# An attention layer in hyperbolic space: blocks of TensorE work in halves, and dots beside the norm chain of the last unit

## The chip, the cores and the metric

The kernel runs on one core of one Trainium2 chip. The metric is the device time of one launch in microseconds (us). The engines of the core are TensorE (PE; weight loads are shown as PEld), VectorE (DVE), ScalarE (ACT), GpSimd (POOL) and SyncE (SP). Each works through its own list of instructions in order, and they wait for each other by semaphores.

## The reference

`x` has 2 batches of 1024 tokens with 256 features, `cond` one row a batch. The layer works in the Poincare ball: `logmap0` and `expmap0` scale a row by a function of its norm, and `mobius_add` adds two rows with factors from their norms and their dot product.

```python
def plin(x, w, b):
    return expmap0(logmap0(x) @ w + b)
...
ada = t_emb @ w_ada + b_ada
sh_msa, sc_msa, g_msa, sh_mlp, sc_mlp, g_mlp = jnp.split(ada, 6, axis=-1)
xn = layer_norm(logmap0(x))
xm = expmap0(xn * (1 + sc_msa) + sh_msa)
q = _to_heads(plin(xm, w_q, b_q))
k = _to_heads(plin(xm, w_k, b_k))
v = _to_heads(plin(xm, w_v, b_v))
...
scores = jnp.einsum('bhqd,bhkd->bhqk', qt, kt) / math.sqrt(HD)
attn = jax.nn.softmax(scores, axis=-1)
out_h = expmap0(jnp.einsum('bhqk,bhkd->bhqd', attn, vt))
attn_out = plin(_from_heads(out_h), w_o, b_o)
attn_t = g_msa * logmap0(attn_out)
x = mobius_add(residual, expmap0(attn_t))
...
ff = plin(plin(xm, w_f1, b_f1), w_f2, b_f2)
ff_t = g_mlp * logmap0(ff)
return mobius_add(residual, expmap0(ff_t))
```

The result is x plus what the layer returns. There are 16 heads of 16 features.

## The kernel before

**Chunks and units.** The 2048 tokens are 16 tiles of 128 rows. A chunk is two tiles (8 chunks, numbers 0 to 7; 4 to 7 are batch 1). For each chunk VectorE makes the modulated rows u, TensorE transposes them (`uT.n`) and multiplies them by the joined weights: `za.n` gives queries and keys of the chunk's first tile (512 columns), `zb.n` those of its second, `zv.n` the values of both (256 columns each). VectorE scales the results, ScalarE squares them (`split`), VectorE works out norms of heads and writes fp16 high and low parts (`parts`), and SP's queue turns them into `qT` and `kT` by transposing DMAs. A wait for the transposes of key tile 6, say, is a wait for `kT.6`.

**Attention.** A group is 4 heads by 512 queries, 8 groups in all. A group has 8 key tiles, and each key tile has two steps, numbered 0 to 255 over all (`exp`): TensorE writes scores for two heads twice (L883), ScalarE takes the exponential of 128x1024 scores (L709). After both steps of a key tile TensorE sums probabilities by values (`sums`, L899, a "|" in the table). Three pairs of PSUM banks hold scores; other TensorE work borrows such a pair (or the bank of sums that is not in use, for the blocks in `IN_SPARE`), and `bank_plan` (L232) works out from the order who waits for whose drained bank. A drained bank is told by `bank_free`.

**Units.** Four tiles make a unit (0 to 3). When its four groups of heads are done (`heads`), TensorE multiplies by w_o (`y.n`, two tiles each; in the last unit `y.6` to `y.9`, one tile each), VectorE and POOL do the norms and factors of the first Moebius addition (`mid`), the layer norm, and the modulated rows u2. The two feed-forward products are folded into one matrix F (`ffF`) and one quadratic form G (`ffG`), which gives the norm in between; `foldT`, `foldF`, `foldP`, `foldB` prepare them early. `u2T` transposes u2, `end` and `end_tanh` finish the unit.

**The order of the work** is written out by hand. `PE_AT` (L129) tells what TensorE does ahead of step 0 (HEAD) and behind the scores of each step; `ACT_AT` the same for ScalarE's exponentials; `DVE_ORDER`, `POOL_ORDER` and `SP_ORDER` are plain lists. `BUSY_BEFORE_Y` and `BUSY_BEFORE_U2T` are numbers of matmuls without a use (L787), which keep TensorE busy ahead of `y.6` and `u2T.6`.

**The last unit** (`last_unit`, L1029) has nothing beside it. VectorE reads each row block of y (`y_row`), takes dots, runs the chain of `mid` and `mid_tanh`, and then interleaves the layer norm's chain of 4-element steps with long row operations: `step(ins, beside)` issues a chain instruction, then the long one, and waits for the first alone. In the second half `u2_dot` (L1138), the copy of `u2T.7` (L1144), the other dots and the chain `u2_norm` follow each other, then the dots with G's result, `end`, the rows of the result, four more dots and `end_norm`. ScalarE squares the rows (L717 to 724), makes a_ times x (L728), squares u2 with the copy of `u2T.6` between the second and the third square (L735 to 739), and squares the result's rows (L741 to 745). Its first squares write their unused output over u2, so they wait for the store of unit 2 (L717).

## Time and profile before

| | |
|---|---|
| median of 3 runs | 402.24 us (402.2 to 403.71) |
| the profiled execution | 400.6 us |
| its span, first to last instruction | 398.8 us |
| mean granted TensorE clock | 0.963 |
| busy: PE, DVE, ACT, POOL | 347.8, 310.2, 288.2, 75.6 us |
| exponentials (L709), 256 of 128x1024 | 247.2 us busy, 1045 ns each |
| sums (L899), 1024 matmuls | 131.8 us busy |
| scores (L883), 512 matmuls | 84.7 us busy |
| first score, last exponential's end, last sum's end | 55.7, 340.1, 341.2 us |

Busy time and idle time are by engine. A line can be that of a helper: L772 is every product of TensorE, L1441, L1445, L1446 and L1449 are VectorE's and POOL's elementwise forms. The idle time in square brackets stands ahead of the instruction, with what ended it. Parts of one row "x8" follow each other without a pause. The ends of matmuls are modelled, so starts are safer than ends. The projections and the output rows and the feed-forward of units 0 to 2 lie between 56 and 341 us, beside the attention; the last unit lies behind.

### The profile page before, as it was taken

What the parts mean: (1) busy time and instruction counts of PE and PEld (TensorE: products, weight loads), DVE (VectorE), ACT (ScalarE), POOL (GpSimd) and SP (SyncE); (2) the same over time, 40 slices, a digit from 0 to 9 for tenths busy, and PEclk for the clock granted to TensorE, in tenths of its full rate; (3) what the DMA queues carried; (4) which work ended last, traced back from release to release, by engine and by line L of the source; (5) the groups of instructions that cost most, each with busy time, mean ns of one, the idle gap of its engine ahead of it and who ended that gap; (6) DMA issues with size and microseconds to landing.
All of it is one profiled execution on the core that took longest, in us unless ns stands there. A gap on an engine that the chain in (4) does not pass through costs nothing.

```text
span 398.8 us, 6475 instructions
## 1 busy us (share of the span) xinstructions
PE 347.8 (87%) x2144; PEld 134.2 (34%) x2144; DVE 310.2 (78%) x1076; ACT 288.2 (72%) x408; POOL 75.6 (19%) x201
## 2 busy tenths in 40 slices
PE   8999999989989999999989989999998989632750
PEld 5356665113222342234412211441411262211540
DVE  4879979964878878998897839677848867779796
ACT  1252348999997969979899999979999949141231
POOL 2032202221010002323215040233131242200000
PEclk9999999999999999999999999999999999965985
DMA  8940550550060520400007100000100000000001
GB/s 282 366 158 7 98 107 2 107 105 2 0 107 1 101 8 2 87 19 2 0 2 99 61 2 1 2 2 0 54 1 2 0 1 2 39 14 2 0 0 53
DMA packets 37779, 18.91 MB, mean 47 GB/s; under 512 B 34545, under 2 KB 34801, under 8 KB 37490
## 3 DMA queue, kind: packets, MB, share of 16 engines
...
q8 instruction: 17, 0.28, 0.3%
...
## 4 chain that ended last, share of the span: by engine, by line
PE 43%; DVE 23%; ACT 22%; issue 9%; POOL 1%; DVEq 0%; POOLq 0%; ACTq 0%
ACT probs L709 15%; PE acc_ps L899 8%; PE acc_ps L772 8%; PE sc_ps L772 7%; ACT w_sb L709 6%; PE sc_ps L883 6%; DVE small L1449 3%; PE sc_ps L804 3%; DVE small L1441 3%; DVE proj L1449 2%; PE sc_ps L795 2%; PE sc_ps L827 2%; PE sc_ps L787 2%; DVE qT L1449 2%; PE sc_ps L800 2%
## 5 line engine op out<-in xcount | busy, mean ns | idle before, releaser
L709 ACT ACTIVATE probs<-sc_ps 128x1024 f32<-128x1024 f32 x192 | 183.6, 1045 | 12.0 <-PE sc_ps L883 11.2
L899 PE MATMUL acc_ps<-probs,v 128*17 128x512 f32 x768 | 98.2, 597 | 0.6 <-ACT probs L709 0.2
L883 PE MATMUL sc_ps<-qT,kT 64*128 64x512 f16 x512 | 84.7, 383 | 12.9 <-ACT probs L709 8.0
L709 ACT ACTIVATE w_sb<-sc_ps 128x1024 f32<-128x1024 f32 x64 | 63.6, 1048 | 12.2 <-PE sc_ps L883 11.9
L883 PEld LDWEIGHTS sc_ps<-qT,kT 64*128 64x128 f16 x512 | 20.0, 93 | 122.3 <-ACT probs L709 74.1
L1441 POOL TENSOR_TENSOR small<-small 128x4 f32<-128x4 f32 (+2 forms) x113 | 45.5, 412 | 58.8 <-DVE small L1441 33.1
L1445 POOL TENSOR_SCALAR small<-small 128x4 f32<-128x4 f32 (+3 forms) x40 | 10.9, 272 | 157.7 <-DVE small L943 69.5
L899 PE MATMUL acc_ps<-w_sb,v 128*17 128x512 f32 x256 | 33.6, 597 | 0.5 <-ACT w_sb L709 0.5
L1449 DVE SCALAR_TENSOR_TENSOR small<-small 128x4 f32<-128x4 f32 (+3 forms) x156 | 29.7, 194 | 4.9
L899 PEld LDWEIGHTS acc_ps<-probs,v 128*17 128x17 f32 x768 | 15.0, 95 | 36.7 <-issue 28.9
L772 PE MATMUL acc_ps<-wqkv_sb,proj 128*128 128x512 f32 (+1 forms) x64 | 24.9, 524 | 1.2 <-ACT proj L651 0.8
L1441 DVE TENSOR_TENSOR small<-small 128x4 f32<-128x4 f32 (+2 forms) x128 | 21.0, 175 | 3.4
L787 PE MATMUL sc_ps<-qT,kT 128*128 128x512 f16 x34 | 9.2, 432 | 13.9 <-DVE lay L1449 13.9
L772 PE MATMUL sc_ps<-wqkv_sb,proj 128*128 128x256 f32 (+1 forms) x64 | 21.1, 467 | 0.0
L1449 DVE SCALAR_TENSOR_TENSOR proj<-acc_ps,small,bqkv_sb 128x512 f32<-128x512 f32 (+1 forms) x16 | 10.0, 646 | 12.5 <-PE acc_ps L772 6.7
L1441 POOL TENSOR_TENSOR v<-proj,small 128x256 f32<-128x256 f32 x8 | 9.7, 1229 | 43.2 <-DVE small L1449 43.2
L1293 DVE STREAM_TRANSPOSE attn<-acc_ps 128x512 f32<-128x512 f32 x16 | 11.4, 711 | 6.2 <-PE acc_ps L899 6.0
L1025 DVE RECIPROCAL small<-small 128x4 f32<-128x4 f32 x8 | 1.4, 171 | 17.7 <-POOL small L1445 17.6
L943 DVE CUSTOM_DVE_ANT_0 mods<-qT 128x256 f32<-128x256 f32 x36 | 14.3, 422 | 1.0 <-DVE small L943 0.3
L772 PEld LDWEIGHTS acc_ps<-wqkv_sb,proj 128*128 128x128 f32 x64 | 11.3, 189 | 10.8 <-issue 9.4
L772 PEld LDWEIGHTS sc_ps<-wqkv_sb,proj 128*128 128x128 f32 x64 | 11.7, 190 | 6.5 <-issue 5.1
L645 ACT ACTIVATE qT<-lay 128x256 f32<-128x256 f32 x16 | 6.5, 436 | 10.1 <-DVE lay L1449 10.1
...
## 6 DMA issues: line engine op xcount, KB each, us to landing
...
```

Source lines behind the costliest of these rows:

```text
L709: act.activation(probs_at[kt % RING][:, 2 * (n % 2):2 * (n % 2) + 2], sc_ps[:, SLOT[n]], ACT.Exp, scale=1.0 / math.sqrt(HD)).then_inc(prob ...
L772: mm = pe.matmul(o, lhs(k), rhs(k), start=(k == 0), stop=(k == KD - 1))
L787: pe.matmul(bank, kT[:, B - 1, 0, 0:P], qT[:, B - 1, 0, 0:QW], start=True, stop=True)
L795: pe.matmul(bank[:, 0:D], identf[:].bitcast(F16)[:, 0:P], identf[:].bitcast(F16), start=True, stop=True)
L804: mm = pe.matmul(bank, cond_sb[:, k, n // 3:n // 3 + 1].to_broadcast([P, P]), ada_sb[:, k, part], start=False, stop=(k == KD - 1))
L883: mm = pe.matmul(sc_ps[:, SLOT[n], j], kT[rows, b, 2 * hg + n % 2, P * kt:P * (kt + 1)], qT[rows, b, 2 * hg + n % 2, QW * qh:QW * (qh + 1) ...
L899: mm = pe.matmul(acc_ps[32 * j:32 * j + HD + 1, g % 2], v1[:, TB * b + kt, HG * hg + j], probs_at[n % RING][:, j], start=(kt == 0), stop=( ...
L943: return dve.tensor_tensor_reduce(junk, a, a, 1.0, 0.0, ALU.mult, ALU.add, total)
L1293: dve.transpose(by_query, acc_ps[:, n % 2]).then_inc(bank_free[n % 2], 1)
L1441: return self.eng.tensor_tensor(o, a, b, op)
L1445: return self.eng.tensor_scalar(o, a, s1, None, op1)
L1449: return self.eng.scalar_tensor_tensor(o, a, s, b, op1, op2)
```

## The change

It does four things. (1) The blocks `za`, `zv`, `zb`, and `y`, `ffG`, `ffF` of units 0 to 2 are written as two entries of the table, `za.n` and `za_.n` and so on, each 256 columns of the bank; the second signals the bank as full, and scores or sums may stand between. `bank_plan` keeps the pair held until `HOLD` steps after the second half. (2) All orders are written anew: in the head `ada.5` comes ahead of `za.1`, `foldT.1` to `foldT.3` behind `zb.1`, `foldP.0` behind the first score; `kT.6` and `kT.7` go ahead of `qT.6`. `IN_SPARE` changes, so that `y.6` and `y.8` share a bank where `y.7` and `y.8` did, and `ffF.6` takes `ffG.7`'s bank where it took `ffG.6`'s. (3) In the last unit ScalarE's first squares write their unused output into `mods` of batch 0 and don't wait for the store; the copy of `u2T.6` follows all four squares; the filling matmuls ahead of `u2T.6` are 40 in place of 24 and wait for `a_ready` in place of `centred_ready`. (4) `clip_beside` issues the first steps of the norm chain with dots between them: `u2_dot` 1 to 3 beside the steps of `u2_norm`, and the end's dots 2 and 3 beside the steps of `end_norm`.

```diff
-BUSY_BEFORE_Y, BUSY_BEFORE_U2T, BUSY_BEFORE_ADA = 10, 24, 40
+HALVED = {"za": TILES // CH, "zv": TILES // CH, "zb": TILES // CH, "y": 2 * LU, "ffG": 2 * LU, "ffF": 2 * LU}
+BUSY_BEFORE_Y, BUSY_BEFORE_U2T, BUSY_BEFORE_ADA = 10, 40, 40
...
-    HEAD: "ada.0 ada.1 ada.2 ada.3 uT.0 za.0 zv.0 zb.0 uT.1 foldT.0 ada.4 foldT.1 za.1 foldT.2 foldT.3 zv.1"
-        " zb.1 foldF.0 uT.2 ada.5 za.2 zv.2 zb.2 uT.3 foldP.0",
-    1: "foldF.1", 4: "| za.3", 6: "zv.3", 8: "zb.3 |", 10: "|", 12: "|", 14: "| |", 17: "|", 18: "|",
-    20: "| foldB.0", 21: "|", 24: "|", 27: "| |", 29: "| uT.4", 31: "|", 33: "za.4", 35: "zv.4", 37: "zb.4 |",
-    40: "| |", 42: "|", 44: "| |", 48: "| |", 51: "| uT.5", 54: "za.5 zv.5", 55: "zb.5", 56: "| |", 58: "|",
-    60: "|", 63: "|", 65: "| |", 66: "|", 68: "|", 69: "uT.6", 70: "y.0 y.1", 72: "|", 74: "| |", 77: "za.6 zv.6",
-    79: "zb.6", 81: "| |", 83: "| |", 85: "|", 88: "| |", 90: "|", 93: "|", 95: "| uT.7", 96: "|", 97: "|",
-    101: "za.7", 102: "zv.7 zb.7", 104: "| |", 106: "| | u2T.0 u2T.1", 107: "|", 108: "ffG.0", 109: "ffG.1",
-    110: "|", 113: "ffF.0", 115: "| |", 117: "ffF.1", 119: "|", 122: "| |", 125: "|", 128: "|", 130: "|", 131: "|",
-    133: "|", 134: "|", 135: "| |", 137: "|", 139: "y.2", 141: "y.3", 143: "|", 144: "|", 147: "|", 149: "|",
...
-    173: "|", 175: "|", 177: "u2T.2 |", 179: "u2T.3 ffG.2 ffG.3", 181: "ffF.2 ffF.3", 183: "|", 184: "|",
-    187: "| |", 189: "|", 191: "|", 193: "| |", 197: "| |", 199: "|", 202: "y.4", 204: "y.5", 206: "|", 208: "| |",
...
-    233: "|", 237: "|", 239: "|", 240: "u2T.4 u2T.5", 241: "ffG.4 ffG.5 ffF.4 ffF.5", 242: "|", 246: "| |",
...
-    255: "| | | y.6 y.7 y.8 y.9 u2T.6 u2T.7 ffG.6 ffG.7 ffF.6 ffF.7",
+    HEAD: "ada.0 ada.1 ada.2 ada.3 uT.0 za.0 za_.0 zv.0 zv_.0 zb.0 zb_.0 uT.1 ada.4 ada.5 foldT.0 za.1 za_.1"
+        " zv.1 zv_.1 zb.1 zb_.1 uT.2 foldT.1 foldT.2 za.2 foldT.3 za_.2 zv.2 zv_.2 foldF.0 zb.2 zb_.2 uT.3",
+    0: "foldP.0", 2: "foldF.1", 5: "za.3 za_.3 zv.3 zv_.3", 7: "zb.3 zb_.3", 8: "| |", 11: "|", 12: "|", 15: "| |",
+    17: "|", 18: "|", 20: "|", 22: "foldB.0", 23: "|", 24: "|", 26: "|", 27: "|", 28: "uT.4", 29: "|",
+    32: "za.4 za_.4", 34: "zv.4 zv_.4", 35: "zb.4 zb_.4", 37: "| |", 40: "| |", 42: "|", 44: "| |", 47: "| |",
+    49: "uT.5 |", 52: "za.5 za_.5 zv.5", 54: "zv_.5", 55: "zb.5 zb_.5", 57: "| |", 59: "| |", 61: "|", 63: "| |",
+    65: "|", 67: "|", 69: "y.0 y_.0 y.1 y_.1 uT.6", 71: "|", 73: "| |", 76: "za.6 za_.6 zv.6 zv_.6",
+    78: "zb.6 zb_.6", 80: "| |", 83: "| |", 85: "|", 87: "|", 88: "|", 91: "| |", 93: "| uT.7", 97: "| |",
+    99: "za.7", 101: "za_.7 zv.7 zv_.7 zb.7", 102: "zb_.7", 104: "| |", 107: "| |", 108: "u2T.0 u2T.1", 109: "|",
+    110: "ffG.0 ffG_.0 ffG.1 ffG_.1", 112: "| |", 113: "ffF.0", 116: "ffF_.0 ffF.1 ffF_.1", 117: "|", 120: "| |",
...
+    140: "y_.2 y.3", 142: "y_.3", 143: "|", 145: "|", 148: "| |", 151: "| |", 155: "| |", 158: "| |", 162: "|",
...
+    179: "u2T.3 ffG.2 ffG_.2 ffG.3 ffG_.3", 181: "ffF.2 ffF_.2 ffF.3 ffF_.3", 183: "|", 185: "|", 187: "|",
+    189: "| |", 191: "|", 194: "| |", 197: "| |", 199: "y.4", 201: "y_.4 y.5", 202: "|", 204: "y_.5", 205: "|",
...
+    231: "| |", 234: "|", 235: "|", 237: "|", 238: "|", 240: "u2T.4 |",
+    241: "u2T.5 ffG.4 ffG_.4 ffG.5 ffG_.5 ffF.4 ffF_.4 ffF.5 ffF_.5",
...
+    255: "| | | | y.6 y.7 y.8 y.9 u2T.6 u2T.7 ffG.6 ffG.7 ffF.6 ffF.7",
 }
 ACT_AT = {
-    HEAD: "ada.0 ada.1 u_first.0 uT.0 u_rest.0 split.0 uT.1 foldT.0 foldT.1 foldT.2 foldT.3 ada.2 ada.3 split.1"
-        " uT.2 ada.4 foldF.0 ada.5 uT.3",
-    1: "split.2 foldP.0 foldF.1", 8: "split.3", 21: "foldB.0", 33: "u_sq.4", 37: "split.4", 51: "u_sq.5",
...
+    HEAD: "ada.0 ada.1 ada.2 u_first.0 uT.0 u_rest.0 ada.3 split.0 uT.1 ada.4 ada.5 foldT.0 split.1 uT.2"
+        " foldT.1 foldT.2 foldT.3 foldF.0",
+    0: "uT.3 split.2", 2: "foldP.0 foldF.1", 7: "split.3", 22: "foldB.0", 32: "u_sq.4", 35: "split.4", 52: "u_sq.5",
...
 SP_ORDER = (
-    "qT.0 qT.1 kT.0 kT.1 qT.2 qT.3 kT.2 kT.3 kT.4 kT.5 qT.4 qT.5 qT.6 kT.6 kT.7 qT.7 qT.8 qT.9 kT.8 kT.9"
...
+    "kT.0 qT.0 kT.1 qT.1 qT.2 qT.3 kT.2 kT.3 kT.4 kT.5 qT.4 qT.5 kT.6 kT.7 qT.6 qT.7 qT.8 qT.9 kT.8 kT.9"
...
-    "ada.0 ada.1 ada.2 ada.4 ada.5 ffF.0 ffF.2 ffF.5 ffG.4 foldF.0 foldF.1 foldT.1 foldT.3 u2T.2 u2T.3"
-    " u2T.7 uT.1 uT.2 uT.5 uT.6 y.2 y.4 y.7 y.8 za.2 za.3 za.4 za.5 za.6 za.7 zb.0 zb.4 zb.6 zv.1"))
+    "ada.3 ffF.0 ffF.2 ffF.5 ffF.6 ffG.4 ffG.7 foldB.0 foldF.0 foldF.1 u2T.2 u2T.3 u2T.4 u2T.6 uT.0 uT.4"
+    " uT.5 uT.6 uT.7 y.0 y.2 y.4 y.6 y.8 za.0 za.1 za.3 za.4 za.5 za.6 za.7 zb.6 zv.2"))
...
                 elif kind == "last_unit":
 
-                    act.wait_ge(stored, 16 * n)
                     for t in range(UT):
                         drained(act, "y", 2 * n + t)
                         square(y_sb[:, t], gz[:, t], s1[:, t:t + 1])
                         act.wait_ge(gy_ready, 2 * n + t + 1)
-                        square(x1[:, t], u2[:, t], s2[:, t:t + 1]).then_inc(ysq_ready, 1)
+                        square(x1[:, t], mods[:, 0, G1 + t], s2[:, t:t + 1]).then_inc(ysq_ready, 1)
                     act.wait_ge(norm_ready, 2 * n + 1)
...
                     u2_square(0)
                     u2_square(1)
-                    copy(tTs[n][:, 0:2].rearrange("p t k m -> p (t k m)"), "u2T", 2 * n)
                     u2_square(2)
                     u2_square(3)
+                    copy(tTs[n][:, 0:2].rearrange("p t k m -> p (t k m)"), "u2T", 2 * n)
...
+            def taken(key, n):
+
+                return banks[BANK_USE[key, n][0]], bank_full[BANK_USE[key, n][0]]
+
+            def project(bank, half, t, part):
+
+                return product(bank[:, D * half:D * (half + 1)], lambda k: uT[:, t, k],
+                               lambda k: wqkv_sb[:, k, D * part:D * (part + 1)])
...
-                    product(bank, lambda k: uT[:, 0, k], lambda k: wqkv_sb[:, k, 0:2 * D]).then_inc(filled, 1)
+                    project(bank, 0, 0, 0)
+                elif kind == "za_":
+                    bank, filled = taken("za", n)
+                    project(bank, 1, 0, 1).then_inc(filled, 1)
                 elif kind == "zv":
                     bank, filled = take("zv", n)
-                    for t in range(CH):
-                        mm = product(bank[:, D * t:D * (t + 1)], lambda k: uT[:, t, k],
-                                     lambda k: wqkv_sb[:, k, 2 * D:3 * D])
-                    mm.then_inc(filled, 1)
+                    project(bank, 0, 0, 2)
+                elif kind == "zv_":
+                    bank, filled = taken("zv", n)
+                    project(bank, 1, 1, 2).then_inc(filled, 1)
                 elif kind == "zb":
                     bank, filled = take("zb", n)
...
                     bank, filled = take(kind, n)
                     if n == 2 * LU:
-                        pe.wait_ge(centred_ready, UT * (n // 2 + 1))
+                        pe.wait_ge(a_ready, 2 * LU + 1)
                         keep_busy(bank, BUSY_BEFORE_U2T)
...
+                def clip_beside(r, n2, t, first, second, third):
+
+                    step(ts(n2, n2, EPS2, ALU.max), first)
+                    step(ts(r.bitcast(I32), n2.bitcast(I32), -0.5, ALU.mult, float(0x5F1FFFF9), ALU.add), second)
+                    step(tt(t, r, r, ALU.mult), third)
+                    link(stt(t, t, -RSQRT[1], n2, ALU.mult, ALU.mult))
+                    link(stt(r, t, RSQRT[0], r, ALU.add, ALU.mult))
+                    link(tt(t, r, r, ALU.mult))
+                    link(stt(t, t, 64 / 9, n2, ALU.mult, ALU.mult))
+                    link(stt(t, t, -10 / 3, t, ALU.add, ALU.mult))
+                    link(stt(r, t, 5.0, r, ALU.add, ALU.mult))
+
                 u2_dot(0)
                 bank, freed = full(dve, "u2T", 2 * n + 1)
                 dve.tensor_copy(tTs[n][:, 2:4].rearrange("p t k m -> p (t k m)"), bank).then_inc(freed, 1)
-                u2_dot(1)
-                u2_dot(2)
-                u2_dot(3, dots_ready)
-                token_step(work, "u2_norm", n)
+                dve.wait_ge(u2sq_ready, UT * (n + 1))
+                clip_beside(r2, usq2, clip2_t, lambda: u2_dot(1), lambda: u2_dot(2), lambda: u2_dot(3, dots_ready))
+                link(ts(r2, r2, A, ALU.mult, 1.0, ALU.min))
+                dve.wait_ge(dots_ready, 3 * n + 2)
...
-                for t in range(UT):
+                def z_dot(t, done=None):
                     dve.wait_ge(gy_ready, 2 * n + UT + t + 1)
-                    dot(gz[:, t], x1[:, t], s3[:, t:t + 1], dots_ready if t == UT - 1 else None)
-                token_step(work, "end_norm", n)
+                    dot(gz[:, t], x1[:, t], s3[:, t:t + 1], done)
+
+                z_dot(0)
+                z_dot(1)
+                dve.wait_ge(ysq_ready, UT * (2 * n + 2))
+                clip_beside(rs12, s12, ts12, lambda: z_dot(2), lambda: z_dot(3, dots_ready), None)
+                mark(ts(r_, r_, A, ALU.mult, 1.0, ALU.min))
+                link(tt(n_, s2, r_s2, ALU.mult))
+                tt(tanh_in, n_, r_, ALU.mult).then_inc(norm_ready, 1)
                 token_step(work, "end_tanh", n)
```

Left out are the lines of the tables that hold sums alone, the new `VectorE` order (it has `uT.4` ahead of `heads.0`, `y.0` and `y.1` ahead of `uT.6`, `heads.6` behind the squares of unit 0's end), and the same rewriting of `zb`, `y`, `ffG` and `ffF` into halves by `out_rows`, `form` and `forward`.

## Rows read from the trace of the kernel before

**Rows 1.** Busy time by stretch: us, PE, PEld, DVE, ACT, POOL, clock, DMA, GB/s
```profile
sum 285.00, PE 270.27 PEld 88.31 DVE 217.67 ACT 259.01 POOL 62.70; mean PE 90.09 PEld 29.44 DVE 72.56 ACT 86.34 POOL 20.90
...
358.00:366.00 8.00, 0.00 (x1) 0.04 (x2) 7.73 (x46) 1.70 (x4) 0.00 (x0) 0.50 0.00 1
```
The first is the sum of the stretches from 56 to 341.

**Rows 2.** What ScalarE's exponentials (L709) sat idle for: us, times
```profile
  PE sc_ps L883: 23.1, 26
```

**Rows 3.** Timeline of ScalarE: start, us, line, operation, count, idle before
```profile
121.28 1.02 ACT L709 ACTIVATE w_sb<-sc_ps 128x1024 f32<-128x1024 f32 x1 [1.21 <-PE sc_ps L883]
...
326.00 1.02 ACT L709 ACTIVATE probs<-sc_ps 128x1024 f32<-128x1024 f32 x1 [4.20 <-PE sc_ps L883]
```

**Rows 4.** Timeline of TensorE: products in the head, and one beside scores
```profile
34.02 1.89 PE L772 MATMUL acc_ps<-wqkv_sb,proj 128*128 128x256 f32 x8
35.75 1.88 PE L772 MATMUL sc_ps<-wqkv_sb,proj 128*128 128x512 f32 x4
...
63.39 1.98 PE L772 MATMUL acc_ps<-wqkv_sb,proj 128*128 128x512 f32 x4
```

**Rows 5.** TensorE and SP around the first score, and transposes to landing
```profile
53.46 1.07 PE L838 MATMUL sc_ps<-w_sb,small 128*32 128x256 f32 x16
...
55.68 0.61 PE L883 MATMUL sc_ps<-qT,kT 64*128 64x512 f16 x4 [0.29 <-issue]
...
86.19 0.39 PE L883 MATMUL sc_ps<-qT,kT 64*128 64x512 f16 x2 [1.56 <-DMA kT<-parts]
...
50.72 2.61 SPq L582 DMA_TRANSPOSE qT<-parts  x2
...
qT<-parts SPq DMA_TRANSPOSE x16, 3.3
```

**Rows 6.** Timeline of all engines, 347 to 350 us: y of the last unit
```profile
347.17 0.42 DVE L1449 SCALAR_TENSOR_TENSOR qT<-sc_ps,bo_sb 128x256 f32<-128x256 f32 x1
...
347.97 0.41 DVE L1449 SCALAR_TENSOR_TENSOR qT<-acc_ps,bo_sb 128x256 f32<-128x256 f32 x1
...
348.44 1.95 PE L772 MATMUL acc_ps<-wo_sb,attn 128*128 128x256 f32 x4 [2.88 <-DVE qT L1449]
...
349.81 0.42 ACT L645 ACTIVATE lay<-qT 128x256 f32<-128x256 f32 x1 [9.58 <-DMA out_x<-lay]
```

**Rows 7.** Timeline of the last unit, 358 to 374 us: fillers, u2, its transposes
```profile
358.27 1.70 ACT L728 ACTIVATE qT<-x_sb,small 128x256 f32<-128x256 f32 x4 [2.15 <-DVE small L1441]
...
366.00 6.85 PE L787 MATMUL sc_ps<-qT,kT 128*128 128x512 f16 x24 [13.90 <-DVE lay L1449]
372.68 0.60 PE L780 MATMUL sc_ps<-identf,lay 128*128 128x128 f32 x4
...
368.94 3.41 PEld L787 LDWEIGHTS sc_ps<-qT,kT 128*128 128x128 f16 x16 [0.28 <-issue]
...
369.53 1.67 DVE L1449 SCALAR_TENSOR_TENSOR lay<-lay,small,mods 128x256 f32<-128x256 f32 x4
...
373.76 0.69 DVE L1144 COPY v<-acc_ps 128x512 f32<-128x512 f32 x1 [2.21 <-PE acc_ps L780]
```

**Rows 8.** Timeline of VectorE: chain steps beside long operations, dots and steps alone
```profile
359.95 0.42 DVE L1085 BATCH_NORM_STATS2 small<-qT 128x6 f32<-128x256 f32 x1
360.28 0.14 DVE L1449 SCALAR_TENSOR_TENSOR small<-small 128x4 f32<-128x4 f32 x1
...
374.37 0.42 DVE L1037 CUSTOM_DVE_ANT_0 mods<-lay,fg_row 128x256 f32<-128x256 f32 x1
...
375.40 0.16 DVE L1445 TENSOR_SCALAR small<-small 128x4 f32<-128x4 f32 x1
375.60 0.17 DVE L1446 TENSOR_SCALAR small<-small 128x4 int32<-128x4 int32 x1
```

**Rows 9.** TensorE's last products and VectorE's first row that reads them
```profile
378.95 5.38 PE L772 MATMUL sc_ps<-fg,v 128*128 128x256 f32 x16 [2.04 <-DVE small L1037]
...
384.02 0.48 DVE L1449 SCALAR_TENSOR_TENSOR qT<-sc_ps,small,lay 128x256 f32<-128x256 f32 x1
```

More of the change, by code:

```diff
@@ L171 @@
 SP_ORDER = (
[L172 to L173 removed]
+    "kT.0 qT.0 kT.1 qT.1 qT.2 qT.3 kT.2 kT.3 kT.4 kT.5 qT.4 qT.5 kT.6 kT.7 qT.6 qT.7 qT.8 qT.9 kT.8 kT.9"
+    " qT.10 kT.10 kT.11 qT.11 qT.12 qT.13 kT.12 kT.13 kT.14 kT.15 qT.14 qT.15 end_tanh.0 end_tanh.1"
     " end_tanh.2 last_unit.3")
@@ L282, in bank_plan @@
             filled[bank] += 1
+        elif kind.endswith("_") and exps:
+            base = kind[:-1]
+            name, member = PAIRS.get(base, (base, None))
+            pair = (name, n if member is not None else n // 2)
+            if pair in holder:
+                until[holder.index(pair)] = exps + HOLD
     return use, before, slot_of
@@ L773, in product, with out_rows, forward, form @@
                 return mm
+            def taken(key, n):
[3 more added lines that the diff above has]
+                               lambda k: wqkv_sb[:, k, D * part:D * (part + 1)])
+            def out_rows(bank, half, tile):
+                return product(bank[:, D * half:D * (half + 1)], lambda k: attnT[:, k, P * tile:P * (tile + 1)],
+                               lambda k: wo_sb[:, k])
+            def forward(bank, half, n):
+                rows = tTs[n // 2][:, 2 * (n % 2) + half]
+                return product(bank[:, D * half:D * (half + 1)], lambda k: rows[:, k], lambda k: fg[:, k, 0:D])
+            def form(bank, half, n):
+                rows = tTs[n // 2][:, 2 * (n % 2) + half]
+                pe.matmul(bank[:, D * half:D * (half + 1)], rows[:, 0], fg[:, 0, D:], start=True, stop=False)
+                return pe.matmul(bank[:, D * half + P:D * (half + 1)], rows[:, 1], fg[:, 1, D + P:],
+                                 start=False, stop=True)
             def turn(bank, tiles):
@@ L927, in _ @@
                     bank, filled = take(kind, n)
-                    rows = tTs[n // 2][:, 2 * (n % 2):2 * (n % 2) + 2]
-                    for t in range(2):
-                        if kind == "ffF":
-                            mm = product(bank[:, D * t:D * (t + 1)], lambda k: rows[:, t, k], lambda k: fg[:, k, 0:D])
-                        else:
-                            pe.matmul(bank[:, D * t:D * (t + 1)], rows[:, t, 0], fg[:, 0, D:], start=True, stop=False)
-                            mm = pe.matmul(bank[:, D * t + P:D * (t + 1)], rows[:, t, 1], fg[:, 1, D + P:],
-                                           start=False, stop=True)
-                    mm.then_inc(filled, 1)
+                    step = forward if kind == "ffF" else form
+                    step(bank, 0, n)
+                    if not has_half(kind, n):
+                        step(bank, 1, n).then_inc(filled, 1)
+                elif kind in ("ffG_", "ffF_"):
+                    bank, filled = taken(kind[:-1], n)
+                    step = forward if kind == "ffF_" else form
+                    step(bank, 1, n).then_inc(filled, 1)
         @block.vector
```

23 lines of the change are left out of this document (16 added, 7 removed), and 21 rows, old and new, of tables (ACT_AT, DVE_ORDER, PE_AT).

## The prediction

> **What bounds the kernel now.** First the busy time by stretch, then who waits for whom, then the order of time. Between the first score (56) and the last sum (341) TensorE is busy 270.3 of 285 us and ScalarE 259.0 [rows 1]. Neither is the clear bound: ScalarE's exponentials stood idle for scores 23.1 us, in 26 places [rows 2]. The longest single ones follow blocks of other TensorE work with no score in between: 1.21 us behind za.5 and zv.5, and 4.20 us behind the feed-forward of unit 2 [rows 3]. Behind 341 comes the last unit, 58 us in which three engines hand single steps to each other, and TensorE's granted clock is 0.50 in the stretch from 358 to 366 [rows 1]. There nearly every microsecond is on the path.
>
> **Splitting alone.** The 16 blocks za and zb (two for each of 8 chunks; two k each, and each fp32 matmul is two instructions) turn from 64 instructions of 512 columns into 128 of 256. In the trace four of 512 took 1.88 us and eight of 256 took 1.89 [rows 4]: I take 0. A four of 512 ahead of other shapes took up to 1.98, so the spread leaves at most 0.1 us a block, 1.6 in all, on either side. zv, y, ffG and ffF only lose the sum's place between their halves; their instructions stay. By the Trainium skill (TensorEngine Tiling (Array Packing), Instruction Overhead) each matmul carries about 60 cycles; that speaks against the change, and by it the sum would be worse by 64 times 25 ns, 1.6 us. The equal durations speak against it. It is rival 4.
>
> **Order of the middle.** Halves that really have a score between them are few: zv.5, za.7, zb.7, ffF.0, y.2 to y.5. I went through the blocks one by one by the time of a half, 1.89 / 2 = 0.95 us [rows 4]. Gains: za.5 to zv.5 falls from four halves to three, so its 1.21 us of idleness [rows 3] falls by 0.9; y.2 to y.5 leave blocks of two halves at most with shorter waits, 0.9 in all. Losses: uT.6 now stands right behind y.0 and y.1 (+0.5), ffG.0 and ffG.1 stand together, and ffF_.0 with ffF.1 (+0.3), u2T.5 moves into the block that costs 4.20 us (+0.4). za.6 to zb.6, za.7 to zb.7, ffG.2 to ffF.3 and the rest of the long block stay as long. The sum is -0.6 us. The number of changes between scores, sums and the rest is 253 before and 252 after, so nothing comes from there. All of this lies on two nearly full engines; the ends for the middle are +2 (every gain is eaten by the other engine) and -4 (a sixth of the 23.1 us goes). I take -0.9, since kT.6 (next part) helps too.
>
> **Head.** ada.5 moves ahead of za.1, foldT.1 to foldT.3 behind it, and foldP.0 (from 53.46 to 55.4, 1.9 us) behind the first score. The first score needs the queries of tile 3. Their transposes are issued from 50.72, the second 1.3 later, and land 3.3 behind the issue, so at 55.3; the score ran at 55.68 [rows 5]. VectorE's chain into parts.1 (over by 50.7, when SP issues) does not get shorter, so the score cannot come earlier by more than 0.4 us, and foldP.0's 1.9 us come on top of the attention's first stage instead of hiding in the wait. Ends: 1.9 lost, or 0.5 won (all of it lies beside ScalarE's work, and the first score comes 0.4 sooner). In return kT.6 goes to SP's queue ahead of qT.6, one transpose (1.3 us) sooner, and the only wait of scores for a transpose, 1.56 us at 86.19 [rows 5], goes or is passed late. The moves on SP cost nothing otherwise: qT.6 is needed only by the second query half. split.2 on ScalarE now stands behind one exponential instead of two, and za.3 to zb.3 end about as late. I take +0.9 for the head.
>
> **Last unit, y.** y.7 and y.8 share a bank, so y.8 waits for VectorE's row 1 (347.97 + 0.41); after the change y.8 shares with y.6 and waits for row 0 (347.17 + 0.42) [rows 6]. That is 0.8 us earlier, and y.8, y.9, rows 2 and 3 and the norm follow in line: -0.8. If y.8 and y.9 ran at the full clock (y.8 took 1.95 us) half of each, up to 0.9 us, would go; not counted, but in the range. ScalarE's squares no longer wait for the store of unit 2 (9.58 us idle [rows 6]). That wait is off the path: its backlog is gone before row 3 arrives. Worth 0, at most 0.2.
>
> **Last unit, second half.** The clock fillers (24 matmuls) start when all rows are centred, at 366.00, and run 6.85 us, so that u2T.6 starts at 372.68. But its rows are ready near 370.4 (four rows from 369.53 in 1.67) [rows 7]. After the change 40 fillers start with a_, near 358.3 (ScalarE's copies that wait for the same semaphore start at 358.27). Seven of 24 ran at 0.43 each before the clock rose (from 366.0 to 368.94), the others at 0.213 (16 loads in 3.41) [rows 7]: 7 x 0.43 + 33 x 0.215 = 10.1 us, end at 368.4. Up to 16 slow ones fit before 370.4. So u2T.6 starts with its rows at 370.45, u2T.7 with rows 2 and 3 at 371.2, and ends near 371.85. ScalarE squares rows 2 and 3 ahead of the copy of u2T.6 and is done with them at 371.85 too. VectorE copies u2T.7 at 371.9 instead of 373.76 [rows 7]: -1.86. Next late is ffG. It can start at 372.5; four tiles of two instructions with 256 columns (0.236 each [rows 4]) and two with 128 are an estimated 2.8 us, so it ends at 375.3, and VectorE wants it at 375.7.
>
> The dots beside the chain: three dots took 1.03 us (374.37 to 375.40), a chain step 0.20 (375.40 to 375.60) [rows 8]. Where a long operation stands beside a step already, the step costs 0.07 and the long one 0.33 (359.95 to 360.28 [rows 8]); with a dot, 0.42 for both instead of 0.545. Three pairs give -0.37, and two pairs in the end's norm -0.25. The Trainium skill (VectorE: DVE Perf Modes, The DRAIN you can't avoid) says that the next operation does not start until the pipe is empty, semaphore or not; then the pairs would give nothing, and the sum be 0.6 us higher, still within the forecast. The rows show a step followed by a long operation 0.07 us later, which speaks against that.
>
> ffF.6 waits for ffG.7's bank instead of ffG.6's, 0.9 us later against VectorE. It started at 378.95 and all 16 ran 5.38; VectorE reads the first rows at 384.02 [rows 9]. From 379.9 the first half ends by 383.4 even at the slow clock: costs 0; if all ran slow, 1.1.
>
> **Sum.** -0.8 - 1.86 - 0.37 - 0.25 = -3.3 for the last unit, +0.9 head, -0.9 middle: -3.3. The profiled execution has 400.6 us (span 398.8, 1.8 around it) and gives 397.3; the median of the runs is 402.24, 1.6 higher. Against that: 399.0.
>
> **Rivals.**
> 1. The middle really gains: many short ends of the 23.1 us idleness close. For it: TensorE stood idle for 14.7 of 285 us, so there is room. Against: the long blocks keep their length. 3 us more: 396.0.
> 2. The early and middle stages give back: foldP.0's 1.9 us in full, the middle 0 to +0.5. For it: two engines at 91 and 95%. -3.3 + 1.9 + 0.5: 401.3.
> 3. The slower end: the fillers are the bound. Nothing wakes the clock early, because they start in a stretch that stood at 0.50 [rows 1]. At 0.43 each, 40 need 17.2 us, end at 375.5 instead of 372.85, and u2T.6 and u2T.7 take about 0.9 each at that clock: VectorE's copy at 377.3, +3.5; ffF slow, +0.6; less 0.8 and 0.6: +2.7 for the unit, 404.9. It decides from the 17th slow filler on. Against: the clock rose after 3 us of the same fillers.
> 4. The 64 more instructions have a fixed price each. By the spread of the rows, 0.1 us a block [rows 4], and with TensorE as the bound all of it shows: 1.6 us more, 400.6. For it: TensorE is 95% busy. Against: 1.89 stands beside 1.88. (This is what the Trainium skill's instruction overhead would do.)
> 5. The change doesn't separate anything (most halves stand together), so the middle is exactly 0 and the head +0.9: 399.9. It is nearly the forecast.
>
> **Chances.** Forecast with rival 5: 0.52, its own range 397.5 to 400.5; rival 1: 0.18; rival 2: 0.20; rival 3: 0.06; rival 4: 0.04. A measurement tells 0.5%, 2.0 us, from no change. Below 400.2 lie rival 1 and most of the forecast: 0.66. Above 404.25 lies rival 3 with a bad middle: 0.07. The rest, 0.27, is within. The range goes from rival 1 (396.0) to just past rival 2 (401.8).
>
> **What would show it.** In the profile after: u2T.6 within 0.2 us of row 1's end and no TensorE work between the fillers and it; VectorE's copy of u2T.7 0.7 us behind its last row; steps 0.42 us apart with dots between; y.8 1.2 us behind row 0's start; ScalarE without the 9.58; the stretch from the last sum to the end shorter by 3.3. First score at 55.3 to 55.8; the score of key tile 6 without a wait; last exponential 0 to 1 us from where it was. Wrong would make it: fillers still running when the rows are ready; ScalarE's idleness before scores under 19 or over 26 us; a new wait for ffF.6.

## The result, and the profile after

The kernel with the change takes 396.15 us (median of 4 runs, 395.61 to 396.63), the one before beside it 402.22 (4 runs, 400.38 to 403.71): ratio 0.9851, 95% interval 0.9808 to 0.9894. It is faster, by 6 us as the medians stand. In the later comparisons the kernel before had medians of 400.74, 401.35 and 400.94 us, and the profiled executions are 400.6 and 396.06, so the change itself is worth 4.5 to 5.2 us.

The two profiled executions put 0.8 of the span's 4.8 us ahead of the last sum's end (341.23 before, 340.43 after) and 4.0 behind it (57.57 and 53.57). First the busy time by stretch (us, then PE, PEld, DVE, ACT, POOL, clock, DMA, GB/s) of the changed kernel:

```profile
56.00:341.00 285.00, 270.89 (x1907) 97.05 (x1900) 217.46 (x706) 259.33 (x321) 61.52 (x177) 1.00 0.14 28
...
358.00:366.00 8.00, 8.00 (x35) 3.38 (x33) 7.45 (x46) 0.00 (x0) 0.00 (x0) 0.92 0.00 1
```

From the first score to the last sum only TensorE's weight loads differ much from [rows 1] (97.05 against 88.31; nothing else by more than 1.2 us). The stretch from 358 to 366, in which TensorE stood still at half its clock, is now full of fillers, at 0.92. What ScalarE's exponentials sat idle for (us, times), 23.1 in 26 before [rows 2]:

```profile
  PE sc_ps L929: 21.9, 23
```

The timeline of the first score, of y in the last unit and of its second half (start, us, engine, line, operation, count, idle before):

```profile
55.34 0.39 PE L929 MATMUL sc_ps<-qT,kT 64*128 64x512 f16 x2 [0.66 <-DMA qT<-parts]
...
346.83 0.42 ACT L660 ACTIVATE lay<-qT 128x256 f32<-128x256 f32 x1 [7.56 <-DVE qT L1518]
...
346.85 1.13 PE L786 MATMUL acc_ps<-wo_sb,attn 128*128 128x256 f32 x4 [2.09 <-DVE qT L1518]
...
347.81 1.03 PE L786 MATMUL sc_ps<-wo_sb,attn 128*128 128x256 f32 x4
...
350.93 0.17 DVE L1514 TENSOR_SCALAR small<-small 128x8 f32<-128x8 f32 x1
...
355.69 0.58 PE L827 MATMUL acc_ps<-qT,kT 128*128 128x512 f16 x1 [6.85 <-DVE small L1510]
...
366.85 1.68 DVE L1518 SCALAR_TENSOR_TENSOR lay<-lay,small,mods 128x256 f32<-128x256 f32 x4
367.78 0.66 PE L820 MATMUL acc_ps<-identf,lay 128*128 128x128 f32 x4 [1.51 <-DVE lay L1518]
...
369.33 0.69 DVE L1203 COPY v<-sc_ps 128x512 f32<-128x512 f32 x1 [0.47 <-PE sc_ps L820]
369.61 1.22 PE L811 MATMUL sc_ps<-fg,v 128*128 128x256 f32 x2 [0.31 <-ACT v L666]
...
370.01 0.42 DVE L1084 CUSTOM_DVE_ANT_0 mods<-lay,fg_row 128x256 f32<-128x256 f32 x1
...
370.35 0.17 DVE L1515 TENSOR_SCALAR small<-small 128x4 int32<-128x4 int32 x1
370.42 0.42 DVE L1084 CUSTOM_DVE_ANT_0 mods<-lay,fg_row 128x256 f32<-128x256 f32 x1
...
370.84 0.42 DVE L1084 CUSTOM_DVE_ANT_0 mods<-lay,fg_row 128x256 f32<-128x256 f32 x1
...
374.28 0.42 DVE L1084 CUSTOM_DVE_ANT_0 mods<-lay,acc_ps 128x256 f32<-128x256 f32 x1 [0.27 <-PE acc_ps L812]
```

Read against [rows 6 to 8]: y.8 takes 1.13 us and not 1.95, ScalarE's squares start with VectorE's row 0, and the chain of `mid` starts 10.50 us behind the last sum (350.93 less 340.43) instead of 12.40 (before, it starts at 353.63, and the last sum ends at 341.23). The fillers are over before u2T.6's rows are ready: TensorE waits for VectorE (1.51), and the copy of u2T.7 comes 0.8 us behind the last row. Dots stand 0.42 us apart with a chain step between them; without one they stood 0.34 apart (three in 1.03 us, [rows 8]), and a step alone took 0.20. New is a wait of 0.27 us for ffG.

### The profile page after: what moved, and what is told of

Its sections match the earlier page's. It is cut to its first block, busy times and chain, and to the rows that moved or that the text cites. A ratio compares the mean times of both kernels' runs of the same rounds, so it can differ in the third digit from the quotient of the medians.

```text
span 394.0 us, 6633 instructions
## 1 busy us (share of the span) xinstructions
PE 348.1 (88%) x2224; PEld 146.2 (37%) x2224; DVE 309.0 (78%) x1076; ACT 288.5 (73%) x408; POOL 76.5 (19%) x201
## 4 chain that ended last, share of the span: by engine, by line
PE 40%; DVE 27%; ACT 18%; issue 7%; DMA 3%; POOL 2%; SPq 1%; ACTq 0%; DVEq 0%; POOLq 0%
PE acc_ps L945 13%; ACT probs L724 12%; PE sc_ps L929 8%; PE sc_ps L786 6%; PE acc_ps L786 6%; DVE small L1518 4%; ACT w_sb L724 4%; DVE small L1510 3%; DVE lay L1518 2%; DVE qT L1518 2%; DMA qT<-parts 2%; PE sc_ps L844 2%; DVE proj L1518 2%; DVE small L1307 2%; DVE parts L1337 2%
## 5 line engine op out<-in xcount | busy, mean ns | idle before, releaser
L945 PE MATMUL acc_ps<-probs,v 128*17 128x512 f32 x768 | 96.7, 596 | 0.4 <-ACT probs L724 0.3
L1510 POOL TENSOR_TENSOR small<-small 128x4 f32<-128x4 f32 (+2 forms) x113 | 43.9, 398 | 52.4 <-DVE small L1510 34.8
L1514 POOL TENSOR_SCALAR small<-small 128x4 f32<-128x4 f32 (+3 forms) x40 | 14.3, 357 | 162.8 <-DVE small L990 68.0
L786 PE MATMUL acc_ps<-wqkv_sb,proj 128*128 128x256 f32 x96 | 23.4, 388 | 1.3 <-ACT proj L666 1.1
L786 PE MATMUL sc_ps<-wqkv_sb,proj 128*128 128x256 f32 x96 | 23.5, 386 | 0.0
L786 PEld LDWEIGHTS acc_ps<-wqkv_sb,proj 128*128 128x128 f32 x96 | 17.3, 190 | 6.5 <-issue 3.6
L786 PEld LDWEIGHTS sc_ps<-wqkv_sb,proj 128*128 128x128 f32 x96 | 17.7, 190 | 4.1 <-issue 1.5
L827 PE MATMUL acc_ps<-qT,kT 128*128 128x512 f16 x50 | 12.9, 421 | 6.9 <-DVE small L1510 6.9
L1518 DVE SCALAR_TENSOR_TENSOR proj<-acc_ps,small,bqkv_sb 128x512 f32<-128x512 f32 (+1 forms) x15 | 9.1, 638 | 11.6 <-POOL small L1515 9.3
```

What stands on the lines that cost most here:

```text
L786: mm = pe.matmul(o, lhs(k), rhs(k), start=(k == 0), stop=(k == KD - 1))
L827: pe.matmul(bank, kT[:, B - 1, 0, 0:P], qT[:, B - 1, 0, 0:QW], start=True, stop=True)
L945: mm = pe.matmul(acc_ps[32 * j:32 * j + HD + 1, g % 2], v1[:, TB * b + kt, HG * hg + j], probs_at[n % RING][:, j], start=(kt == 0), stop=( ...
L1510: return self.eng.tensor_tensor(o, a, b, op)
L1514: return self.eng.tensor_scalar(o, a, s1, None, op1)
L1518: return self.eng.scalar_tensor_tensor(o, a, s, b, op1, op2)
```

## The experiments

All times are medians. Where less than 1 us matters, the profiled executions are compared, and in them the start of every sixth exponential. By that clock the changed kernel is 1.1 to 1.7 us behind the one before at steps 6 to 18 and 3.75 behind at step 36, 1.4 behind at step 102, 0.7 ahead at 114 and about 1.0 ahead from 210 to the end.

**x1_tail: the last unit alone.** The kernel before, its orders kept, with only this (cut):

```diff
-BUSY_BEFORE_Y, BUSY_BEFORE_U2T, BUSY_BEFORE_ADA = 10, 24, 40
+BUSY_BEFORE_Y, BUSY_BEFORE_U2T, BUSY_BEFORE_ADA = 10, 40, 40
-                        pe.wait_ge(centred_ready, UT * (n // 2 + 1))
+                        pe.wait_ge(a_ready, 2 * LU + 1)
-                    act.wait_ge(stored, 16 * n)
...
```

> The kernel before with the last unit of the changed kernel alone (banks of y.6 and y.8, no wait for the store, order of the squares, 40 fillers behind a_, dots beside the chain), all orders ahead of it as before. Theory (the two profiles are right: the last unit gives 4.0 us, what lies ahead 0.8): span behind the last sum 53.6 us instead of 57.6, end of the last sum unchanged at 341.2, time 4.0 us under before, 398.2. Rival (the median moved 6.1 us, so what lies ahead of the last unit gives 2 us or more and the profile of before was a lucky one): still about 398, and the middle alone then shows the other 2. Rival 2 (y.8 and y.9 at the full clock was luck of the clock's phase): 3.1 us under before.

397.33 us (395.62 to 399.62, 6 runs) against 400.74: ratio 0.9909 (0.988 to 0.9937), 3.4 to 3.6 us less. The last unit carries most of the gain: from the last sum's end to the end of the span it takes 53.5 us, as in the changed kernel. The profiled execution of this run is the slowest of the six and shows what spreads the runs of this kernel. Timeline of TensorE, then windows:

```profile
57.36 0.61 PE L882 MATMUL sc_ps<-qT,kT 64*128 64x512 f16 x4 [1.84 <-DMA qT<-parts]
57.90 4.54 PE L826 MATMUL acc_ps<-w_sb,v 128*128 128x256 f32 x12
```

```profile
60.00:62.00 2.00, 2.00 (x7) 1.56 (x6) 1.41 (x2) 2.00 (x4) 0.00 (x0) 0.50 0.00 0
```

The queries' transposes landed late, TensorE waited for them, and its clock then went to half: the last sum ended at 344.3, 3 us later than before, without any change in that part.

**x2_middle: orders and halves alone.** The changed kernel with the last unit as before (the full edit of x1_tail, reversed).

> The changed kernel with the last unit as it was: new orders and halves alone. Theory: 0.8 us under before (401.4), last sum's end near 340.4, tail 57.6. Rival: 2 us or more under before (400.2 or less) with the same profile of the last unit, since the median moved 1.5 us more than the profiled executions did.

400.24 us (12 runs), ratio 0.9985 (0.9972 to 0.9998): 0.5 us less, with the last sum ended at 340.7. Head and middle together are worth 0.5 to 0.8 us.

**x3_together: the eight separated places joined.** The changed kernel, with zv.5, za.7, zb.7, ffF.0 and y.2 to y.5 each without a score between its halves:

```diff
-52: "za.5 za_.5 zv.5", 54: "zv_.5",
+52: "za.5 za_.5 zv.5 zv_.5",
-199: "y.4", 201: "y_.4 y.5", 202: "|", 204: "y_.5",
+199: "y.4 y_.4", 201: "y.5 y_.5", 202: "|",
...
```

> The changed kernel with the nine pairs of halves that have a score between them put together again (zv.5, za.7, zb.7, ffF.0, y.2, y.3, y.4, y.5), every other place as changed. Theory (the split places give little): within 0.7 us of the changed kernel, ScalarE's idleness before scores 22 to 23 us. Rival (scores between halves are what shortens the middle): 1.5 us or more over the changed kernel, idleness over 23.5 us.

400.78 us (12 runs), ratio 0.9996 (0.9984 to 1.0008): 4.6 us more than the changed kernel, so that the total is that of the kernel before although the gain of the last unit is still in it. The last sum ends at 344.9, 4.5 later than in the changed kernel and 3.7 later than before. (What was expected speaks of nine pairs; it lists eight, and eight were joined.) My theory, that so few splits are worth little, fell. ScalarE's idleness before scores is 26.0 us where the changed kernel has 21.9: nearly all of the loss. The exponentials fall behind for good at steps 54, 102, 114, 144, 204 and 210, by 0.5 to 0.9 each, 4.5 in all. Step 54, first the changed kernel, then this one:

```profile
120.33 1.13 PE L786 MATMUL sc_ps<-wqkv_sb,proj 128*128 128x256 f32 x4
121.39 0.39 PE L929 MATMUL sc_ps<-qT,kT 64*128 64x512 f16 x2
```

```profile
120.84 0.61 PE L929 MATMUL sc_ps<-qT,kT 64*128 64x512 f16 x4
122.35 0.39 PE L929 MATMUL sc_ps<-qT,kT 64*128 64x512 f16 x2 [0.91 <-ACT probs L724]
```

With zv_.5 done already, TensorE has two scores to give and then waits 0.91 us for ScalarE to free a bank. With zv_.5 kept back, that wait is filled. So a split does two things: the score comes one half sooner, and the other half is work for the time in which no bank is free. At this place `bank_plan` gives the scores the same banks in both kernels. At scores 105 and 106, 144 to 146 and 205 to 208 it does not, since a joined block is held for a shorter time, so the losses at 144 and 204 may not be those of the split alone.

**z1_oldsplit: the same eight splits in the old orders.** The kernel before with halves (cut):

```diff
-202: "y.4", 204: "y.5", 206: "|",
+202: "y.4", 203: "y_.4", 204: "y.5", 205: "y_.5", 206: "|",
...
```

> The kernel before, with its own orders, due times and last unit, in which the blocks are halves and scores stand between them at the same eight places as in the changed kernel: zv.5, za.7, zb.7, ffF.0, y.2, y.3, y.4, y.5. With the new orders, joining these eight places again cost 4.6 to 4.9 us. Theory A (a split is worth what TensorE would idle for a score bank behind it, and the old orders have such places too): 2 to 4.5 us faster than before. Theory B (the new orders were drawn up around the splits and moved work into the places where the halves now give room; the old orders did not need it): within 1 us of before. Telling: the starts of the exponentials behind steps 54, 102, 114, 144 and 204, each 0.5 to 0.9 us earlier by A, unchanged by B.

406.34 us (6 runs) against 400.94, ratio 1.0133 (1.0104 to 1.0161): 5.4 slower. Neither theory gave that. The profile names two costs (0.8 us of the profiled span is late transposes, as in x1_tail). First what ended the idle time of the exponentials, then TensorE at step 40 and ScalarE between steps 204 and 210:

```profile
  PE sc_ps L927: 22.8, 26
  PE acc_ps L943: 4.1, 4
```

```profile
105.49 0.39 PE L927 MATMUL sc_ps<-qT,kT 64*128 64x512 f16 x2 [1.11 <-ACT w_sb L721]
...
291.04 1.94 ACT L721 ACTIVATE w_sb<-sc_ps 128x1024 f32<-128x1024 f32 x2 [1.43 <-PE acc_ps L943]
```

At 291.04 ScalarE waits for sums: with a half in each gap between scores no sum gets in, and the buffers of probabilities run full. Such waits were 0.7 us before and are 4.1 here, in four places; at 291.04 they put the exponentials back by 0.8. At 105.49 the place has no separated halves at all. There the bank plan is the cause: it holds a pair until `HOLD` steps behind the second half, and it does so even for zb_.4, whose own bank lies elsewhere. So score 39, which took the banks of score 33 and zv.4 before, now takes those of score 37, and score 40 those of score 38, whose exponential ScalarE has only begun: 1.11 us. The wait for the sums that follows there (0.64 us ahead of exponential 40) comes of it, as the sums stand behind the late score. The plan differs in this way at five places (39, 81, 106, 145, 208), and around them some 2.6 of the 4.3 us arise that this kernel loses behind its first score. Worked out without the longer hold, the plan is that of the kernel before, score by score. So this run changes two things at once, the splits and the hold; what the eight splits alone would do in the old orders is not shown, as no run has them without the hold. The new orders lie so that the same two rules cost less.

**x4_whole: fewer instructions.** The changed kernel, but za with za_ and zb with zb_ are one product of 512 columns wherever they stand together.

```diff
-project(bank, 0, 0, 0)
+product(bank, lambda k: uT[:, 0, k], lambda k: wqkv_sb[:, k, 0:2 * D]).then_inc(filled, 1)
```

> The changed kernel with za and zb written as one product of 512 columns wherever both halves stand together (14 of 16 blocks), so 56 matmuls and weight loads fewer. Theory (a matmul of 256 columns costs half of one of 512): within 0.5 us of the changed kernel, the four or eight matmuls 1.88 to 1.99 us. Rival (a fixed price for each matmul, 25 ns): 1.4 us faster than the changed kernel.

395.92 us (6 runs), ratio 0.9891 (0.9861 to 0.9922), and every exponential within 0.2 us of the changed kernel's. Rival 4 is refuted: 56 matmuls fewer with the same columns give nothing that shows, where a price of 25 ns each would have given 1.4 us.

**y4_more: five more places for a score.** In the changed kernel a score goes between the halves of y.1, of zv.6 and of ffF.3, and in unit 2 one goes ahead of ffF.4 and one between ffF.4 and ffF.5, which stay whole; the sum of step 243 follows them.

```diff
-76: "za.6 za_.6 zv.6 zv_.6",
+76: "za.6 za_.6 zv.6", 77: "zv_.6",
...
```

> The changed kernel with five more places where a score stands between halves: behind y.1's first half, zv.6's, ffF.3's, and in unit 2 ahead of ffF.4 and between ffF.4 and ffF.5. Theory (x3_together: each place is worth 0.5 to 0.95 us where ScalarE starves): 3 to 4 us faster than the changed kernel, ScalarE's idleness before scores 18 us. Rival (in these places the score finds no free pair of banks, or the DVE work behind them sets the time): less than 1 us.

397.53 us (6 runs), ratio 0.9904 (0.9875 to 0.9933): 1.3 more than y3_fill46 beside it, which is as fast as the changed kernel. In the profiled executions the split of zv.6 costs 0.7, the scores moved in unit 2 (steps 241 to 252) cost 1.2, and the other two give nothing. Timeline of ScalarE at zv.6, first the changed kernel, then this one:

```profile
152.47 0.85 ACT L703 ACTIVATE proj<-proj 128x768 f32<-128x768 f32 x1 [0.25 <-DVE proj L1518]
```

```profile
153.29 0.84 ACT L702 ACTIVATE proj<-proj 128x768 f32<-128x768 f32 x1 [0.95 <-DVE proj L1517]
```

The block ends later, VectorE's rows with it, and ScalarE's split.6 stands waiting ahead of exponentials in its queue. Here a block on which ScalarE's next instruction hangs gains nothing from being split. In unit 2 ScalarE gets its first score 2.7 us earlier, but TensorE then waits for exponentials:

```profile
323.56 1.97 PE L785 MATMUL sc_ps<-fg,v 128*128 128x256 f32 x8 [1.21 <-ACT probs L723]
...
330.19 0.39 PE L928 MATMUL sc_ps<-qT,kT 64*128 64x512 f16 x2 [0.91 <-ACT probs L723]
```

The bank plan differs there too: score 242 gets the banks of score 241 where it had those of 239. Whether the places or the plan cost the 1.2 us was not separated.

**z2_foldP46: foldP.0 back ahead of the first score**, and 46 fillers.

```diff
-... zb.2 zb_.2 uT.3", 0: "foldP.0", 2: "foldF.1",
+... zb.2 zb_.2 uT.3 foldP.0", 2: "foldF.1",
```

> The changed kernel with foldP.0 back ahead of the first score, as before, and 46 fillers behind the centred rows in place of 40. The changed kernel's exponentials start 1.1 to 1.7 us behind those of before from steps 6 to 18. Theory A (ScalarE's and TensorE's foldP.0 among the first scores costs this): steps 6 to 18 start 0.5 to 1.5 us earlier than in the changed kernel, and the end is 0 to 1 us earlier, since the two kernels' exponentials meet again at steps 60 to 90 whatever the early ones did. Rival (the lateness comes from uT.1, zv.1 and the orders ahead of the first score): steps 6 to 18 within 0.3 us and the first score 0.3 us later: the same time or up to 0.5 us slower. The fillers: 0 by the run with 46 alone.

402.24 us (12 runs) against 400.94, ratio 1.0018 (0.9993 to 1.0042): 6 us more than the changed kernel, 5.8 more than z3_ybank beside it. Neither theory gave that. ScalarE and TensorE at the third score:

```profile
61.11 0.61 ACT L666 ACTIVATE attn<-sc_ps 128x512 f32<-128x512 f32 x1
...
61.82 0.61 PE L929 MATMUL sc_ps<-qT,kT 64*128 64x512 f16 x2 [4.29 <-issue]
62.36 5.04 PE L867 MATMUL acc_ps<-w_sb,v 128*128 128x256 f32 x16
```

The third score needs the bank of foldP.0. ScalarE's copy out of it stands behind two exponentials, uT.3 and split.2 and ends at 61.72, and TensorE sits for 4.29 us. (The profile shows no releaser; the bank plan gives this score foldP.0's bank, and the times agree.) Then foldF.1 runs at half the clock, 5.04 where it took 3.72. The kernel before gives that score foldP.0's bank too, but has foldF.1 ahead of it; in the changed one it gets the banks of the first score, and foldP.0's goes to the fifth. So this run doesn't price foldP.0's move, which stays open; it shows something else. Against the changed kernel, the 5.6 us lost by step 6 are 5.4 at step 108 and 5.4 at the last exponential. With these orders there is no slack in the middle that would take in a late head.

**y1_fill24: fillers as before**, 24 of them behind the centred rows.

```diff
-BUSY_BEFORE_Y, BUSY_BEFORE_U2T, BUSY_BEFORE_ADA = 10, 40, 40
+BUSY_BEFORE_Y, BUSY_BEFORE_U2T, BUSY_BEFORE_ADA = 10, 24, 40
```

> The changed kernel with 24 fillers that wait for the centred rows, as before. Theory (the fillers stood in the way of u2T.6): u2T.6 2.3 us behind its rows, VectorE's copy of u2T.7 1.9 us later, 1.6 to 1.9 us over the changed kernel. Rival (the half clock that ffG meets after the change gives it back): under 1 us over.

398.82 us (12 runs), ratio 0.994 (0.9914 to 0.9966): 2.6 over y3_fill46 beside it. TensorE's timeline:

```profile
364.02 7.79 PE L827 MATMUL acc_ps<-qT,kT 128*128 128x512 f16 x24 [13.91 <-DVE lay L1518]
...
371.64 0.60 PE L820 MATMUL acc_ps<-identf,lay 128*128 128x128 f32 x4
```

u2T.6 waits for the fillers until 371.64 instead of starting at 367.78: the bound that the change removes. It costs more than the 1.6 to 1.9 expected, since the 24 fillers took 7.79 us here and 6.85 before [rows 7].

**y3_fill46: 46 fillers** in place of 40.

> The changed kernel with 46 fillers in place of 40. Theory (the pause of 1.5 us ahead of u2T.6 lets the clock fall while ffG runs, and VectorE waits 0.27 us for it): fillers end at 367.6, 0.2 us ahead of the rows; ffG at the full clock, 0.27 us faster than the changed kernel. Rival (they end too late, or the clock falls all the same): 0 to 0.5 slower.

396.25 us (6 runs), ratio 0.9874 (0.9844 to 0.9903): no difference. Six fillers more took 2.3 us more (12.89 for 46, 10.58 for 40), not the 1.3 expected. They now reach to u2T.6 (it starts at 368.69, 0.7 late by its rows), ffG runs at full clock and its wait is gone: one pays for the other.

**y2_dots: dots ahead of the chains**, as before, not beside them.

> The changed kernel with the dots ahead of the chains again. Theory: a pair of a step and a dot costs 0.42 beside each other and 0.545 apart, so 0.6 us over the changed kernel, less 0.27 for the wait for ffG that goes: 0.3 to 0.6. Rival (the pipe drains behind every operation of VectorE, so nothing is won): 0.

396.51 us (6 runs), ratio 0.9896 (0.9856 to 0.9937); the span is 394.3 against 394.0. The pairs gain 0.3 us in the end. In `u2_norm` they gain 0.39 (from the copy of u2T.7 to ffG's first dot 3.78 us against 4.17 here), but 0.25 of it goes into the wait for ffG, which this run doesn't have; the rest comes from the end's norm.

**z3_ybank: the old banks of y.** In `IN_SPARE`, y.7 takes the place of y.6.

```diff
-y.0 y.2 y.4 y.6 y.8
+y.0 y.2 y.4 y.7 y.8
```

> The changed kernel with the old banks for the last output rows: y.7 moves to the bank in which y.6 was, so that TensorE waits for VectorE's rows again before its third and fourth pieces. Theory A (what the banks give is the 0.8 us wait alone): 0.8 us slower. Theory B (the wait is also what kept TensorE at half its clock for the last piece, which took 1.95 us before and 1.13 us after): 1.6 to 2.0 us slower, and y.8's piece takes 1.9 us again at a lower granted clock. Rival C (the queue of VectorE sets the end of this stretch either way): within 0.3 us.

396.45 us (6 runs), ratio 0.9887 (0.986 to 0.9915).

```profile
347.19 1.13 PE L786 MATMUL acc_ps<-wo_sb,attn 128*128 128x256 f32 x4 [2.88 <-DVE qT L1518]
...
350.71 0.17 DVE L1514 TENSOR_SCALAR small<-small 128x8 f32<-128x8 f32 x1
```

The old wait is back (2.88), y.8 still takes 1.13, and the chain starts 10.73 us behind the last sum instead of 10.50. The banks are worth 0.2 us here: VectorE's own work on rows 0 and 1 bounds this stretch once TensorE runs at full clock. Against the kernel before, which differs in this stretch by the store's wait alone, the chain starts 1.67 us sooner (10.73 for 12.40).

**z4_store: ScalarE waits for the store again.**

```diff
+                    act.wait_ge(stored, 16 * n)
-                        square(x1[:, t], mods[:, 0, G1 + t], s2[:, t:t + 1]).then_inc(ysq_ready, 1)
+                        square(x1[:, t], u2[:, t], s2[:, t:t + 1]).then_inc(ysq_ready, 1)
```

> The changed kernel in which ScalarE's squares of the last unit write their unneeded products over the buffer that the last store reads, and so wait for that store again, as before. The prediction gave this wait 0, at most 0.2 us. Theory A (y.8 and y.9 now come 2 us earlier, so that the store lands behind them: it is issued at 346.4 in the changed kernel and takes some 2.6 us, while the squares there start at 346.8): ScalarE's first square starts at about 349, 2 us later, and the end is 0.7 to 2 us later. Rival (the third square, not the first, sets VectorE's next step, and ScalarE catches up): within 0.3 us of the changed kernel.

397.59 us (6 runs, 397.09 at least), ratio 0.9914 (0.9888 to 0.9939): 1.1 over z3_ybank beside it, 1.4 in the span over the changed kernel.

```profile
346.88 1.98 PE L787 MATMUL acc_ps<-wo_sb,attn 128*128 128x256 f32 x4 [2.08 <-DVE qT L1519]
...
349.04 0.42 ACT L660 ACTIVATE lay<-qT 128x256 f32<-128x256 f32 x1 [9.74 <-DMA out_x<-lay]
...
352.09 0.08 DVE L1085 DVE_READ_ACCUMULATOR2_ANT small<- 128x1 f32 x1
...
352.37 0.17 DVE L1515 TENSOR_SCALAR small<-small 128x8 f32<-128x8 f32 x1 [0.20 <-ACT lay L660]
```

ScalarE works off its squares until 352.3 and VectorE waits for the last: the chain starts at 352.37, 1.44 us later than in the changed kernel. And y.8 and y.9 ran at half the clock (1.98 and 1.90), by which VectorE's dots ended at 352.17: 1.2 us late on their own. Either of the two would have cost more than 1 us, so the run prices them together.

## Why the prediction was right

Faster was right, and the time lies within the range, but only 0.15 us above its lower end and outside the forecast's own 397.5 to 400.5. The number is that of rival 1, and not by its mechanism: rival 1 wanted 3 us more from the middle, and head and middle together gave 0.8 more than the sum had. The profiled execution came to 396.06 where the sum gave 397.3. So the sum was near partly by luck, as the terms of head and middle were both too small and of opposite sign. By its steps:

- **Last unit, second half** (-1.86 and -0.37). The start of `mid` to ffG's dots went from 24.29 to 22.18 us, -2.11 against -2.23. Mechanism and size were right. y1_fill24 shows the mechanism by itself, at 2.6 us. Rival 3 did not come: the fillers ended in time.
- **The next late** was ffG, as named, but I let it end 0.4 us early. It started at 369.61 at half the clock, behind TensorE's waits of 1.51 us for u2T.6's rows and 0.23 for u2T.7's: its first piece took 1.22 us where y3_fill46, without these waits, has 0.70. Cost 0.24, where I had 0.
- **Dots in the end's norm** -0.23 against -0.25, and ffF.6 caused no wait, as forecast.
- **Last unit, y: the step that was mis-sized.** I gave the banks -0.8 and the store's wait 0, at most 0.2. Together the part gave -1.9. With the store's wait gone, the banks are worth 0.2 (z3_ybank); the store's wait is worth 1.7 with the old banks (z3_ybank against before) and 1.4 with the new ones (z4_store). In the kernel before, the chain started with VectorE's last dot at 353.63 and ScalarE was through its squares at 353.57, so the wait itself was hardly on the path. What went with it is the half clock of y.8 and y.9, and that the one brings the other isn't shown (last section). My argument for the store ("its backlog is gone before row 3 arrives") held only for the kernel before, in which row 3 itself was late, through y.8 and y.9 at half the clock. With both at full clock, which I had only in the range, the rows come 2 us sooner and meet the backlog. Two delays lay side by side, and I priced one with the other left in place.
- **Head** +0.9: the exponentials are 1.1 to 1.7 us behind at steps 6 to 18, so the sign was right and the size too small. What of it is foldP.0's isn't settled. kT.6's wait is gone.
- **Middle** -0.9: -0.8 for head and middle together in the trace, 0.0 by my sum, so the middle gave some -2. The number was near, the working wasn't. I took a split as one half less ahead of a score and found 0.9 at zv.5 and 0.9 for y. x3_together shows 4.6 us that hang on the eight splits in the new orders, and z1_oldsplit that the same eight in the old orders, with the longer hold, lose 4 to 5. Orders, splits and bank plan have to be priced together: the new orders with the eight places joined end the last sum 3.7 us later than before.
- **Splitting alone** 0: right (x4_whole), and so rival 4 was wrong. The Trainium skill (TensorEngine Tiling (Array Packing), Instruction Overhead) gives each matmul about 60 cycles; x4_whole doesn't show them in matmuls that follow one another. Rival 5, that nothing is separated to effect, is refuted by x3_together.
- **The DRAIN you can't avoid** (the Trainium skill, VectorE: DVE Perf Modes). Dots with a chain step between them start 0.42 us apart and without one 0.34, so the step costs some 0.08 there and 0.20 alone, against the prediction's reading of the page. The same section adds that a next operation that isn't held starts earlier, which the prediction left out and with which these rows agree. In the end it was worth 0.3 us.
- **Profile against median.** I put the median 1.6 us over the profiled execution. The changed kernel's median is within 0.1 of it. More than half of the 2.85 us between forecast and median is this. Late transposes, which show as a late first score in x1_tail, may account for part of the spread of either kernel; only profiled executions could show it.
- **Signs.** u2T.6 started with row 1's end, the score of key tile 6 had no wait, and ScalarE's 21.9 us lie within 19 to 26, as named. One sign was misstated: y.8 came 0.5 us behind row 0's start (346.85 and 346.37), as the row's own 0.42 us says, and not 1.2.
